# LayerNorm pieces of a scan placed differently, loads of the first attention unit among stores, a bias column moved, last stores on two queues

## What was changed

1. The plan: the rstd piece at offset 25 was two activations, Ln and Exp. Now Ln stays at offset 25 and Exp stands at 26. GpSimd's scaling of chunk 1 was one quarter in each of four steps; now it is one, two and one in three steps.
2. `load_unit` and `load_values` issue the loads of an attention unit. The buffers and semaphores of unit 0 are made ahead of `finish_kv` (its q and k buffers lie over `g.x1`), and unit 0 is loaded in `finish_kv`: q after the store of tile `LEFT + 16`, k after `LEFT + 22`, the four pieces of v after `LEFT + 28`, 30, 32 and 34. `attend2` starts its loads at unit 1.
3. The matmuls of the bias column stand ahead of the fourth block's tiles instead of behind them.
4. Of the last 16 stores ACT issues the eight of q 0 and 2 and SP the eight of q 1 and 3. SP issued all of them.

```diff
 G3 = 3 * C
 HS = 64.0
 EARLY = 3
+AHEAD = 3
 RING = 6
 TILES = 3 * H2
 W_AT = 20
...
                 tiles += 1
             i += 1
     for n in range(EARLY):
-        for at, item in [(15, ("square", n, 0)), (18, ("square", n, 1)), (25, ("rstd", n))] + [
+        for at, item in [(15, ("square", n, 0)), (18, ("square", n, 1)), (25, ("log", n)), (26, ("rstd", n))] + [
                 (28 + 2 * k + half, ("modulate", n, k, half)) for k in range(4) for half in range(2)] + [
                 (37, ("high", n, 0)), (40, ("high", n, 1))]:
             i = ready(n) + at
...
                     pool.wait_ge(init, 2)
                 G.tensor_scalar(p_scaled, p, P_IN_P, None, MUL).then_inc(pool_done, 1)
                 G.tensor_scalar(g3, drive[:, W1 * j:W1 * j + W1], 1.0 / 3, None, MUL).then_inc(pool_done, 1)
-                n, k = divmod(j - TB - 7, TB)
-                if n >= 0 and k < 4:
+                n, at = divmod(j - TB - 7, TB)
+                for k in ((0,), (1, 2), (3,))[at] if n >= 0 and at < 3 else ():
                     pool.wait_ge(xhat_ready, 8 * n + C * k + 2)
                     for b in range(4 * k, 4 * k + 4):
                         last = G.tensor_scalar(xc[:, 1, TB * b:TB * b + TB], xc[:, 1, TB * b:TB * b + TB],
...
                 act.wait_ge(xc_ready, 8 * n + 4 * c + 4)
                 A.activation(square[:, c, :], xc[:, c, :], ACT.Square).then_inc(sq_ready, 1)
 
-            def root(n):
+            def logarithm(n):
                 act.wait_ge(var_full, 4 * n + 4)
                 A.activation(rstd[:, :], VAR[:, :], ACT.Ln, bias=g.eps6[:, :]).then_inc(log_ready, 1)
+
+            def root(n):
                 act.wait_ge(log_ready, n + 1)
                 A.activation(rstd[:, :], rstd[:, :], ACT.Exp, scale=-0.5).then_inc(rstd_ready, 1)
...
                 kind, *of = act_at.get(i, (None,))
                 if kind == "square":
                     squared(*of)
+                elif kind == "log":
+                    logarithm(*of)
                 elif kind == "rstd":
                     root(*of)
                 elif kind == "modulate":
...
                 pe.wait_ge(lo_ready, i + 1)
                 product(g.coup_hi, th_lo, False, True).then_inc(coupled_ready, 1)
                 piece(i)
+
+
+def load_unit(sp, g, u, what):
+
+    hg, bg = divmod(u, 4)
+    s = u % AHEAD
+    if what == "q":
+        sp.dma_start(g.q_raw[s].rearrange("p h n b t -> p (h n b t)"),
+                     g.q_dram[hg, bg].rearrange("d h n x -> d (h n x)")).then_inc(g.d_q[s], 16)
+    elif what == "k":
+        sp.dma_start(g.k2[s].rearrange("p h n b t -> p (h n b t)"),
+                     g.k_dram[hg, bg].rearrange("d h n x -> d (h n x)")).then_inc(g.d_k[s], 16)
+    else:
+        for n in range(4):
+            load_values(sp, g, u, n)
+
+
+def load_values(sp, g, u, n):
+
+    hg, bg = divmod(u, 4)
+    s = u % AHEAD
+    values = g.v_dram[n, bg].rearrange("(b t) c -> t b c", b=BB)
+    sp.dma_start(g.v2[s][TB * n:TB * n + TB, :, :], values[:, :, 512 * hg:512 * hg + 512]).then_inc(g.d_v[s], 16)
 
 
 def finish_kv(nc, ctx, a, g):
...
             for v, (m, i) in enumerate(todo):
                 sp.wait_ge(tile_out[v % 2], v // 2 + 1)
                 store_tile(sp, g, m, i, stage[:, v % RING, :]).then_inc(d_tile[v % RING], 16)
+                if v == LEFT + 16:
+                    for w in range(LEFT + 12 - RING, LEFT + 12):
+                        sp.wait_ge(d_tile[w % RING], 16 * (w // RING + 1))
+                    load_unit(sp, g, 0, "q")
+                if v == LEFT + 22:
+                    load_unit(sp, g, 0, "k")
+                if v in range(LEFT + 28, LEFT + 36, 2):
+                    load_values(sp, g, 0, (v - LEFT - 28) // 2)
             for v in range(len(todo) - RING, len(todo)):
                 sp.wait_ge(d_tile[v % RING], 16 * (v // RING + 1))
             sp.wait_ge(g.d_keep, 16)
...
                 last.then_inc(var_full, 1)
             for v in range(3, LEFT):
                 tile(v)
-            pe.wait_ge(xl_ready, 2 * C)
-            for v in range(LEFT, len(todo)):
-                tile(v)
             pe.wait_ge(g.d_ow, 16)
             for c in range(C):
                 for h in range(H2):
                     last = M.matmul(bank[0][:, c:c + 1], g.ow_raw[:, h, P * c:P * c + P], g.vec[:, V_VB + h:V_VB + h + 1],
                                     start=(h == 0), stop=(h == H2 - 1))
             last.then_inc(bias_full, 1)
+            pe.wait_ge(xl_ready, 2 * C)
+            for v in range(LEFT, len(todo)):
+                tile(v)
 
         @block.vector
         def _(dve):
...
     with nc.Block() as block:
         @block.sync
         def _(sp):
-            for u in range(UNITS):
-                hg, bg = divmod(u, 4)
+            for u in range(1, UNITS):
                 if u >= AHEAD:
                     sp.wait_ge(q_turned, 4 * (u - AHEAD + 1))
-                sp.dma_start(q_raw[:, u % AHEAD, :, :, :, :].rearrange("p h n b t -> p (h n b t)"),
-                             g.q_dram[hg, bg].rearrange("d h n x -> d (h n x)")).then_inc(d_q[u % AHEAD], 16)
+                load_unit(sp, g, u, "q")
                 if u >= AHEAD:
                     sp.wait_ge(s_full, 4 * (u - AHEAD + 1))
-                sp.dma_start(k2[:, u % AHEAD, :, :, :, :].rearrange("p h n b t -> p (h n b t)"),
-                             g.k_dram[hg, bg].rearrange("d h n x -> d (h n x)")).then_inc(d_k[u % AHEAD], 16)
+                load_unit(sp, g, u, "k")
                 if u >= AHEAD:
                     sp.wait_ge(o_full, 4 * (u - AHEAD + 1))
-                for n in range(4):
-                    values = g.v_dram[n, bg].rearrange("(b t) c -> t b c", b=BB)
-                    sp.dma_start(v2[TB * n:TB * n + TB, u % AHEAD, :, :],
-                                 values[:, :, 512 * hg:512 * hg + 512]).then_inc(d_v[u % AHEAD], 16)
+                load_unit(sp, g, u, "v")
 
         @block.tensor
         def _(pe):
...
             eng.wait_ge(gil_out, 2 * C * n + m + 1)
         else:
             eng.wait_ge(gi_out, G3 * n + m + 1)
+
+    def store(eng, lap, q):
+        for b in range(4):
+            eng.dma_start(out[4 * q + b, TB * lap:TB * lap + TB, :],
+                          o_sb[TB * b:TB * b + TB, q, :]).then_inc(d_out[q], 16)
 
     with nc.Block() as block:
         @block.tensor
...
                 act.wait_ge(fill_full, len(uses) + q + 1)
                 act.wait_ge(d_out[q], 64 * (LAPS - 1))
                 A.activation(o_sb[:, q, :], FB[(len(uses) + q) % 3][:, 0:D], ACT.Copy).then_inc(o_out, 1)
+                act.wait_ge(o_out, 4 * (LAPS - 1) + q // 2 + 1)
+                store(act, LAPS - 1, q)
 
         @block.vector
         def _(dve):
...
 
         @block.sync
         def _(sp):
-            def store(lap, q):
-                for b in range(4):
-                    sp.dma_start(out[4 * q + b, TB * lap:TB * lap + TB, :],
-                                 o_sb[TB * b:TB * b + TB, q, :]).then_inc(d_out[q], 16)
-
             sp.dma_start(g.w_x[:, :, :], a["L3_cond_W_ih"].rearrange("(c p) n -> p c n", p=P)).then_inc(g.d_gru, 16)
             sp.dma_start(g.w_h[:, :, :], a["L3_cond_W_hh"].rearrange("(c p) n -> p c n", p=P)).then_inc(g.d_gru, 16)
             for lap in range(LAPS - 1):
                 for q in range(4):
                     sp.wait_ge(o_out, 4 * lap + q + 1)
-                    store(lap, q)
-            for q in range(4):
-                if q % 2 == 0:
-                    sp.wait_ge(o_out, 4 * (LAPS - 1) + q // 2 + 1)
-                else:
-                    sp.wait_ge(o_last, q // 2 + 1)
-                store(LAPS - 1, q)
+                    store(sp, lap, q)
+            for q in (1, 3):
+                sp.wait_ge(o_last, q // 2 + 1)
+                store(sp, LAPS - 1, q)
             for q in range(4):
                 sp.wait_ge(d_out[q], 64 * LAPS)
...
             g.v_dram = nc.dram_tensor("values", [4, NB, P, H2 * D2], F32, kind="Internal").ap()
             g.q_bias = sb(scan, "q_bias", [P, H2])
             g.out_b2 = sb(scan, "out_b2", [P, C])
+            g.d_q, g.d_k, g.d_v = ([scan.enter_context(nc.semaphore(f"d_{n}{i}")) for i in range(AHEAD)] for n in "qkv")
+            first = g.x1[:, :, :, :].rearrange("p t c b -> p (t c b)").rearrange(
+                "p (s h n b t) -> p s h n b t", s=2, h=4, n=4, b=BB)
+            g.q_raw, g.k2 = [first[:, 0]], [first[:, 1]]
+            g.v2 = [sb(scan, "v2_0", [P, BB, 512])[:, :, :]]
             g.ow_raw = g.drive[:, 0:T, :, :].rearrange("p t c b -> p (t c b)").rearrange("p (h n) -> p h n", h=H2)
             with ExitStack() as early:
                 g.x_hi = sb(early, "x_hi", [P, C, 512], F32R)
```

More of the change, by code:

```diff
@@ L1337, in attend2 @@
     sem = lambda name: ctx.enter_context(nc.semaphore(name))
-    HG, UNITS, GROUPS, AHEAD, PR = 4, 16, 64, 3, 4
+    HG, UNITS, GROUPS, PR = 4, 16, 64, 4
     ow_h = sb("ow_hi", [P, 2, HG, D], F32R)
@@ L1342, in attend2 @@
```

(15 more changed lines are left out.)

## The computation

```python
x = x + _L0_cond_ref(...)                       # attention
x = x + _L1_cond_ref(cond, cond, x, coupling, bias)
x = x + _L2_cond_ref(x, cond, ...)              # adaLN, attention, FFN
x = x + _L3_cond_ref(cond, x, ...)              # GRU

# L1, one of four stages of each of 128 steps
i_couple = jnp.tanh(q) @ coupling.T
dq = q - q ** 3 / 3.0 - p + drive + i_couple + bias
dp = EPSILON * (q + ALPHA - BETA * p)

# L2
x1 = _ln(x) * (1.0 + scale1) + shift1           # _ln: (x - mean) * rsqrt(var + eps)
qkv = (x1 @ qkv_w + qkv_b).reshape(Bc, Tc, 3, H, DH)
attn = softmax(q @ k * DH ** -0.5)
x = x + gate1 * ((attn @ v) @ out_w + out_b)
x = x + gate2 * (gelu(_ln2(x) @ ffn_w1 + ffn_b1) @ ffn_w2 + ffn_b2)

# L3, each of 128 steps
r, z = sigmoid(i_r + h_r), sigmoid(i_z + h_z)
h = (1.0 - z) * tanh(i_n + r * h_n) + z * h
```

## The kernel as it stood

| | |
|---|---|
| time, median of 3 (lowest, highest) | 1721.58 us (1719.33, 1726.82) |
| the profiled execution: time, span | 1717.91 us, 1715.9 us |
| granted TensorE clock, mean of the span | 0.836 |
| busy: PE, DVE, ACT, POOL | 1391.8, 1226.4, 827.0, 315.6 us |
| HBM moved | 70.06 MB read, 54.53 MB written |
| a store of one tile (256 KB), issue to landing, median | 2.3 to 2.4 us |
| a load of `q_raw` (1024 KB), issue to landing, median | 10.0 us |

### Profiler output for the unedited kernel

One profiled execution on the slowest core, in us unless ns is written; L12 is line 12 of the kernel. 1 busy time (PEld: TensorE's weight loads), 2 busy tenths in 40 slices (PEclk: granted clock), 3 DMA queues, 4 the chain that ended last, 5 costly groups with the idle time before them and its releaser, 6 DMA issues. The chain is left out here.

```text
span 1715.9 us, 47637 instructions
## 1 busy us (share of the span) xinstructions
PE 1391.8 (81%) x16714; PEld 1070.0 (62%) x16714; DVE 1226.4 (71%) x6993; ACT 827.0 (48%) x3110; POOL 315.6 (18%) x616
## 2 busy tenths in 40 slices
PE   6889884444579977996899996998998589999865
PEld 4377653333456655664566785888885477777754
DVE  5357769999999999999997323666664556666754
ACT  3557853333445554555454215666664544444322
POOL 2015521111121111112110103222221211111110
PEclk8979995555569987997799997999999798979855
DMA  3000001110013311331235549777631300000000
GB/s 131 0 1 2 2 2 51 51 51 2 2 41 110 106 45 57 106 100 39 69 106 185 172 159 291 214 207 188 195 86 49 86 2 3 3 14 3 15 15 14
DMA packets 102838, 127.64 MB, mean 74 GB/s; under 512 B 6108, under 2 KB 79432, under 8 KB 97352
## 3 DMA queue, kind: packets, MB, share of 16 engines
q1 hardware_dynamic: 102128, 122.46, 23.1%
q0 software_dynamic: 272, 2.10, 0.6%
q10 hardware_dynamic: 200, 0.05, 0.0%
HBM read 70.06 MB, written 54.53 MB: 73 GB/s over the span
## 5 line engine op out<-in xcount | busy, mean ns | idle before, releaser
L999 PE MATMUL bank<-s_tanh_hi,coup_hi 128*128 128x16 f16 x2048 | 136.6, 176 | 164.3 <-ACT s_tanh_hi L989 163.0
L999 PEld LDWEIGHTS bank<-s_tanh_hi,coup_hi 128*128 128x128 f16 x2048 | 90.3, 102 | 267.7 <-ACT s_tanh_hi L989 262.9
L910 POOL TENSOR_SCALAR s_p_scaled<-s_p 128x32 f32<-128x32 f32 x128 | 37.4, 292 | 576.8 <-DVE s_p L893 555.6
L999 PE MATMUL bank<-s_tanh_lo,coup_hi 128*128 128x16 f16 x2048 | 135.8, 176 | 2.2
L989 ACT ACTIVATE s_tanh_hi<-s_s 128x32 f16<-128x32 f32 x256 | 58.7, 229 | 162.5 <-DVE s_s L827 158.4
L1475 ACT ACTIVATE prob<-bank,neg_max 128x128 f32<-128x128 f32 x256 | 90.7, 367 | 91.9 <-DVE neg_max L1515 91.9
L999 PE MATMUL bank<-s_tanh_hi,coup_lo 128*128 128x16 f16 x2048 | 127.2, 171 | 0.0
L659 PE MATMUL bank<-x_hi,w_hi 128*128 128x512 f32 x256 | 120.9, 472 | 2.5 <-DVE x_lo L1169 2.5
L1539 DVE TENSOR_TENSOR o_lo<-bank,o_hi 128x512 fp32r<-128x512 f32 x64 | 44.2, 691 | 92.1 <-ACT o_hi L1486 92.1
L999 PEld LDWEIGHTS bank<-s_tanh_lo,coup_hi 128*128 128x128 f16 x2048 | 88.9, 101 | 32.0 <-DVE s_tanh_lo L821 1.0
L1756 PE MATMUL bank<-h_hi,w_h_hi 128*128 128x16 f16 x1536 | 91.4, 172 | 21.4 <-DVE h_hi L1974 21.4
(11 more groups left out here) (307 smaller groups left out, 4456.9 us busy)
## 6 DMA issues: line engine op xcount, KB each, us to landing
queries<-tile_stage SPq DMA_DIRECT2D x64, 256.0 KB, 2.3
keys<-tile_stage SPq DMA_DIRECT2D x64, 256.0 KB, 2.3
values<-tile_stage SPq DMA_DIRECT2D x64, 256.0 KB, 2.4
q_raw<-queries SPq DMA_DIRECT2D x16, 1024.0 KB, 10.0
k<-keys SPq DMA_DIRECT2D x16, 1024.0 KB, 12.1
v<-values SPq DMA_DIRECT2D x64, 256.0 KB, 6.5
x<-in_L_cond_qkv_w_dram SPq DMA_DIRECT2D x6, 1024.0 KB, 5.1
x_tok<-in_x_dram SPq DMA_DIRECT2D x4, 512.0 KB, 5.6
```

Source lines behind the costliest of these rows:

```text
L910: G.tensor_scalar(p_scaled, p, P_IN_P, None, MUL).then_inc(pool_done, 1)
L999: ins = nc.tensor.matmul(coupled[:, B * m:B * m + B], w[:, o:o + P], th[:, B * c:B * c + B], start=(first and c == 0 and m == 0), stop=(la ...
```

## Measured

Run time went down by 1.1%.

| | before | changed |
|---|---|---|
| median (lowest, highest) of 4 runs each | 1722.01 us (1719.33, 1726.82) | 1703.91 us (1702.46, 1705.55) |
| ratio, with its 95% interval | | 0.9892 (0.9871 to 0.9913) |
| the profiled execution: time, span | 1717.91, 1715.9 us | 1705.08, 1703.3 us |
| granted clock in it | 0.836 | 0.843 |

The account below looks back on a forecast made before the run. The prediction took chains, not any engine's total work, as the bound. Scan savings of 1.7 and 3.3 us, 7 us at the border and 3 us at the end summed to 15 us: 1706.5 us, range 1699 to 1714.

Parts of the forecast that it names:

- three sources of gain: Scan pieces, 1.7 and 3.3 us; border between scan and attention, 7 us; last stores at the end, 3 us.
- attention's start: Border: scores at 1032.8 instead of 1038.56 us, 5.7 sooner; q wait gone, about 2; perhaps 1 back; 7 us taken.
- The plan: Scan, three blocks: Exp one stage later saves 1.7 us; GpSimd done a step earlier on chunk 1 saves 3.3 us.
- The table switch: Scan: Tanh between Ln and Exp takes a table without Exp, more loads stall the ring; 1726 us; slower given 0.05.
- The tail: End of kernel: 16 store issues took 7.27 us on one queue; on two queues 3 us go.
- The bias column: Border: its 9.40 us move ahead, filling a 2.45 us gap; tiles some 7 us later; attention near 1030 against 1029.4.
- The wait for the next unit's q: Attention: next unit's loads stand in front of the queue, which takes out about 2 us of waiting for q.
- GpSimd's base sum: Start of the attention: this 7 us sum, started no earlier, gives perhaps 1 us of the gain back.
- The stores between which the loads stand: Border: 3 MB of loads delay stores by up to 5 us; six stage buffers at 1.36 us a tile hide it.

## Looking back

### Why the prediction was right, and where it was not

The forecast was 15 us less, 1706.5 us, with a range of 1699 to 1714 us. Measured were 1703.9 us, 18 us less than before, and 1705.1 us, 15.6 us less, when both were run again. The three sources of gain were named rightly. That the total came so close is in part luck: between the two profiles all stretches together make 12.6 us, the forecast for the attention's start was 2 us too high, and what the medians show beyond the profiles comes from nothing that the forecast had.

**The main cause**, though not by much, is that the first attention unit's q, k and v are in place when the attention starts. With these loads put back into the attention alone, the kernel took 1712.6 us, against 1703.9 and 1705.1 us in the two measurements of the whole change; in the traces the attention's last Exp then came 264.5 us after its start instead of 257.2. Against the kernel before (261.7 us) the attention is 4.5 us shorter. Next come the pieces placed differently in the scan, 4.7 us in the six stages that hold them (with the old placing alone: 1710.6 us), and the last stores on two queues, 2.8 us (with one queue alone: 1708.9 us).

**The plan, forecast 5 us: right.** The step was that ACT's tanh is a link of every stage and that what fits into 0.9 us of idle time costs nothing. The stages with rstd went from 4.20 to 3.66 us, those with the high part of chunk 1 from 2.48 to 1.46, three of each, and both came back when the plan alone was undone. The whole scan became 2.2 us shorter in the profile of the changed kernel and 3.4 to 4.4 us in five others that have this plan.

**The table switch, the way to the slower side: did not happen.** Had Tanh between Ln and Exp taken a table without Exp, each block would have had a third load. There are still six loads in the scan, three at Ln and three at Tanh.

**The tail, forecast 3 us: right.** The time from the GRU's last tanh to the end went from 11.3 to 8.4 us, and back to 11.3 with one queue.

**The bias column, forecast to fill a gap of 2.45 us and to leave the attention's start 0.6 us later: right in its sum, but the clock was left out.** The forecast moved 9.4 us of matmuls ahead of the tiles, let the tiles come 7 us later, and put some 3.5 us of eviction and store behind the last one. Measured: PE came to the tiles after 8.4 to 9.6 us instead of 2.5, so 6 to 7 us later, the tail was 3.6 us, and the attention started 103.6 to 105.1 us after the scan in six profiles with the bias ahead, 104.2 us in the kernel before. The move gains nothing. What the forecast didn't ask is at what clock the first tiles run. PE's clock fell to half during the bias, and these tiles ran at half the rate; in the kernel before they did too, behind an idle gap. In the one profile with only the bias put back behind the tiles the clock stayed full there, the 48 tiles took 65.6 us instead of 67.3 to 68.4, and the attention started after 101.2 us. But that was the fastest of its four runs, and their median of 1704.9 us is that of the whole change, so the column's place is worth nothing that the times can tell.

**The attention's start, forecast 7 us, measured 5.0: the first link was right, the next was overlooked.** The scores were forecast 2.8 us after the start instead of 9.2 and came after 2.2. The wait for the next unit's q, forecast to go, went (2.3 us before). But the prediction gave GpSimd's base sum 1 us of harm, by delaying GpSimd's own next work. In fact it held VectorE: two subtractions of 0.7 us took 2.15 and 4.09 us and ended 0.55 us after GpSimd's two sums, and the first maximum stood behind them. With the subtractions moved two slots on, the first Exp came 5.0 us after the start of the attention instead of 9.5, and the kernel took 1701.3 us. Before the change the subtractions began 0.4 us ahead of the sum's end and took 1.58 us together. So of the forecast 7 us the trace of the changed kernel shows 5.0 up to the last Exp, 0.5 ahead of the attention and 4.5 in it.

**The stores between which the loads stand: right.** Stores among the loads took up to 6.5 us to land instead of 2.3, some 4 us more where up to 5 had been allowed. This did not stall PE: the 48 tiles took 67.3 and 67.8 us in two profiles of the changed kernel and 67.7 us with the loads alone put back.

**What stays open.** The traces put the whole gain at 10 to 15 us (12.6 between the two profiles, 10 to 15 from the profiles with one part undone), and the medians say 18.1 and 15.6, with intervals that reach down to 15 and 12. In the later measurements the runs of the kernel before had mean clocks from 0.831 to 0.843 and those of the changed kernel, of both measurements, 0.840 to 0.846, so some of the gain may lie in a clock that fell less often; why it would was not tried. The plan undone cost 5 to 11 us in whole time for 4.7 us of stages, and its slower runs had lower clocks, too.

### What to carry to other kernels

Where two stages meet over memory, issue the next stage's first loads as soon as their data have landed, between the stores of the last one. Then look at what else the engines do in the first microseconds of the new stage, since work that lay hidden behind the load stands in front of the chain once the load is gone. In a chain that every engine serves, a piece costs only what exceeds the idle time of its engine in that one stage, so cut pieces to that size. Tiny matmuls put ahead of large ones delay these by all that exceeds the gap, and here they gained nothing: count what they hid where they stood, and look at the clock behind them.

### What the runs showed of the hardware

- A VectorE instruction with two inputs in SBUF was held by a running GpSimd instruction that reads SBUF: 2.15 and 4.09 us instead of 0.7, each ending 0.55 us after it. A VectorE reduction from PSUM in the same place took its 0.69 us. The Trainium skill, "SBUF — State Buffer", section "SBUF: two separate sides", says that the two engines share one port pair as an exclusive lock, taken by VectorE instructions with two SBUF inputs; the traces agree, with these numbers.
- While PE ran 64 matmuls of one column for 8.7 to 10 us, its granted clock fell from 2.4 to 1.2 GHz in all eight profiles, though each shows PE as busy all the time. Where tiles stood behind them (six profiles), these ran at 1.2 GHz for the next 3.7 to 6.0 us. In the kernel before the tiles ran at 1.2 GHz for 3.4 us without that, behind idle times of PE of 1.6 and 2.45 us; in the profile with the bias put back behind the tiles two such idle times brought no fall.
- The 128 GRU steps, the same in all kernels, took 310.7 to 315.4 us in eight profiles. Seventeen us of the same steps had a mean clock of 0.51 in the profile before and 0.80 in the changed one, so a difference of 2 us between two profiles says little where such stretches occur.
